# First weight turned by transposing transfers, and squares of tile 0 made by ScalarE, in a ternary-weight attention and feed-forward layer

**Trace summary.** How to read it: one execution, slowest core, us unless ns; L and a number is a source line. 1 busy time by engine, 2 the same in 40 slices (tenths; PEclk the granted TensorE clock), 3 DMA queues, 4 the chain that set the end, 5 groups by cost and what they waited for, 6 DMA issues and landing times.

```text
span 1143.6 us, 16757 instructions; the slowest of 8 cores (1136.4 to 1143.6 us)
## 1 busy us (share of the span) xinstructions
PE 1070.5 (94%) x5733; PEld 509.8 (45%) x5733; DVE 596.6 (52%) x936; ACT 422.5 (37%) x761; POOL 15.7 (1%) x33
## 2 busy tenths in 40 slices
PE   3888966988999999999999999999999999999997
PEld 1333334533445444544445444454445444444443
DVE  4888898767443543444434444344444554445333
ACT  5677787624431243213432144212431143114300
POOL 0000000010000000000000000000000000000000
PEclk9998875999999999999999999999999999999999
DMA  8444468355123311141121410251103310221011
GB/s 254 138 140 142 135 183 224 113 153 180 39 39 91 111 38 19 38 147 38 38 54 58 130 37 1 56 166 38 38 19 92 130 38 1 75 73 38 1 53 58
DMA packets 27382, 97.63 MB, mean 85 GB/s; under 512 B 3469, under 2 KB 3725, under 8 KB 27300
## 3 DMA queue, kind: packets, MB, share of 16 engines
q1 hardware_dynamic: 23332, 84.23, 22.4%
q0 software_dynamic: 3728, 12.25, 5.8%
q10 hardware_dynamic: 240, 0.07, 0.0%
HBM read 87.79 MB, written 17.31 MB: 92 GB/s over the span
## 4 chain that ended last, share of the span: by engine, by line
PE 86%; DVE 6%; issue 5%; DMA 2%; ACT 1%; DVEq 0%; ACTq 0%; POOLq 0%; SPq 0%
PE fcb L440 37%; PE pjp L452 35%; PE pjp L503 2%; PE xp L452 1%; PE xp L492 1%; PE xp L590 1%; PE xp L551 1%; PE fcb L452 1%; DVE r L1117 1%; PE pt L426 1%; DVE below L1167 1%; DVE below L1173 1%; DMA r<-v 1%; DMA xy<-wpj 1%; PE xp L640 0%
## 5 line engine op out<-in xcount | busy, mean ns | idle before, releaser
L440 PE MATMUL fcb<-xnT,Sfc 128*128 128x512 bf16 x2048 | 464.4, 385 | 2.3 <-DVE r L1117 2.1
L452 PE MATMUL pjp<-Spj,r 128*128 128x512 fp8e4 x1920 | 425.7, 381 | 0.0
L440 PEld LDWEIGHTS fcb<-xnT,Sfc 128*128 128x128 bf16 x2048 | 197.8, 99 | 237.7 <-issue 14.6
L1117 DVE TENSOR_TENSOR r<-fcb,rpp 128x512 bf16<-128x512 f32 x256 | 176.2, 689 | 243.0 <-ACT rpp L813 242.7
L452 PEld LDWEIGHTS pjp<-Spj,r 128*128 128x128 bf16 x1920 | 185.5, 98 | 221.6 <-issue 6.6
L813 ACT ACTIVATE rpp<-fcb,hsc 128x512 f32<-128x512 f32 x256 | 175.3, 686 | 221.0 <-PE fcb L440 219.9
L1089 DVE TENSOR_TENSOR xy<-pjp,oscb 128x512 f32<-128x512 f32 x60 | 41.3, 688 | 162.1 <-PE pjp L452 162.1
L804 ACT ACTIVATE xnT<-pt 128x1024 bf16<-128x1024 bf16 x32 | 32.7, 1020 | 140.1 <-PE pt L426 140.1
L787 ACT ACTIVATE lv<-mv,cvecs 128x1 f32<-128x1 f32 x64 | 18.8, 293 | 151.9 <-DVE mv L1062 84.2
L503 PE MATMUL pjp<-identb,tern 128*128 128x128 bf16 x512 | 47.5, 247 | 16.5 <-DVE tern L1177 16.4
L503 PEld LDWEIGHTS pjp<-identb,tern 128*128 128x128 bf16 x512 | 36.9, 111 | 39.3 <-issue 35.5
(11 more groups left out here) (142 smaller groups left out, 588.4 us busy)
## 6 DMA issues: line engine op xcount, KB each, us to landing
out<-xy SPq DMA_DIRECT2D x32, 512.0 KB, 2.9
xy<-x SPq DMA_DIRECT2D x31, 512.0 KB, 4.0
xs<-x SPq DMA_DIRECT2D x29, 512.0 KB, 4.6
xy<-wfc SPq DMA_DIRECT2D x16, 512.0 KB, 3.8
xy<-wpj SPq DMA_DIRECT2D x13, 512.0 KB, 4.4
stg<-wpj SPq DMA_DIRECT2D x11, 512.0 KB, 4.7
stg<-wfc SPq DMA_DIRECT2D x10, 512.0 KB, 3.6
xs<-wpj SPq DMA_DIRECT2D x8, 512.0 KB, 4.9
```

Of the source, the lines that this page charges most:

```text
L440: mm = te.matmul(fcb[n % 3][:, 0:TT], s_fc[:, dci * HF + hc * 128:dci * HF + hc * 128 + 128], xnT[:, dci * TT:(dci + 1) * TT], start=(dci ...
L452: mm = te.matmul(dst, r2[:, hc * TT + s * 128:hc * TT + s * 128 + 128], s_pj[:, hc * D + half * 512: hc * D + half * 512 + 512], start=(hc ...
L1117: ve.tensor_tensor(r2[:, hc * TT:(hc + 1) * TT], fcb[n % 3][:, 0:TT], rpp[n % 2][:], ALU.mult).then_inc(v_r2, 1)
```

**Old kernel.**

| what | before |
|---|---|
| time, median of 3 (lowest to highest) | 1145.41 us (1143.93 to 1147.39) |
| profiled execution: time, span of its slowest core | 1145.17 us, 1143.6 us |
| spans of the eight cores | 1136.4 to 1143.6 us |
| busy share of the span: TensorE, VectorE, ScalarE | 94%, 52%, 37% |
| chain that ended last: TensorE, VectorE, DMA, ScalarE | 86%, 6%, 2%, 1% |
| mean granted TensorE clock, slowest core | 0.971 |

**Reference program.**

```python
def _bitlinear(x, w):                       # w: [out, in]
    scale = clip(mean(abs(w), axis=1), 1e-05, None)      # one per row
    tern  = clip(round(w / scale), -1, 1)                # -1, 0, 1
    return x @ (tern * scale).T

def ffn(x, fast_b, w_fc, w_proj, u, v, gate):   # w_fc [4096,1024], w_proj [1024,4096]
    h = _bitlinear(x, w_fc) + gate * (x @ v.T @ fast_b.T @ u.T)   # rank 16
    r = maximum(h, 0)
    return _bitlinear(r * r, w_proj)

x = x + layernorm(attention(layernorm(x)))      # changes 129 of a core's tokens
x = x + layernorm(ffn(layernorm(x)))            # all tokens
```

**Patch.**

`dma_start_transpose`, issued from SyncE's queue, reads the bf16 tile `tern` in SBUF and writes its eight transposed blocks into `Sfc`, for the 32 units of the first weight. TensorE's `unit` and ScalarE's `evac` are left for the second weight alone. `fc(0, hc)` and the reuse of the three `tern` buffers wait for the transfer's semaphore. For tile 0 the relu uses the scale `thr` in place of `hsc2` (its square), and ScalarE squares the relu's result (`square`); VectorE's square is left for tiles 1 to 7. The transfer of unit m stands in SyncE's program ahead of the load of unit m + 9.

```diff
--- before.py
+++ after.py
@@ -207,6 +207,7 @@
         d_idf = sem("d_idf")
         d_x0 = [sem("d_x00"), sem("d_x01")]
         d_stg = [sem(f"d_stg{i}") for i in range(NSLOT)]
+        d_tr = [sem(f"d_tr{i}") for i in range(3)]
         d_xs = [sem("d_xs0"), sem("d_xs1")]
         d_xr = [sem("d_xr0"), sem("d_xr1")]
         d_out = [sem("d_out0"), sem("d_out1")]
@@ -264,6 +265,7 @@
         p_fc = sem("p_fc")
         a_rl = sem("a_rl")
         v_r2 = sem("v_r2")
+        a_r2 = sem("a_r2")
         p_pj = sem("p_pj")
         v_x1 = sem("v_x1")
         a_x1 = sem("a_x1")
@@ -285,8 +287,13 @@
         def _(sync):
             def wload(n):
 
-                if n >= NSLOT:
-                    sync.wait_ge(v_ab, n - NSLOT + 1)
+                m = n - NSLOT
+                if m >= 0:
+                    sync.wait_ge(v_ab, m + 1)
+                    if m < NFU:
+                        sync.dma_start_transpose(
+                            sfc3[:, :, m * 128:m * 128 + 128], tern[m % 3][:]
+                        ).then_inc(d_tr[m % 3], 16)
                 if n < NFU:
                     src = t_wfc[n * 128:(n + 1) * 128, :]
                 else:
@@ -382,7 +389,7 @@
             piece = lambda t, q: t[q * 128:(q + 1) * 128, :]
 
             gp.dma_start(identb[:], t_id[:, :]).then_inc(d_cst, 16)
-            gp.wait_ge(p_un, NUNIT)
+            gp.wait_ge(p_un, NPU)
             rows(0)
             gp.dma_start(mask[:], t_mw[:, :]).then_inc(d_msk, 16)
             gp.dma_start(msB[:], t_ms[:, :]).then_inc(d_msk, 16)
@@ -430,10 +437,12 @@
 
             def fc(j, hc):
                 n = HCN * j + hc
-                if n > 2:
-                    te.wait_ge(v_r2, n - 2)
+                if 2 < n < HCN + 3:
+                    te.wait_ge(a_rl, n - 2)
+                elif n > 2:
+                    te.wait_ge(v_r2, n - 2 - HCN)
                 if j == 0:
-                    te.wait_ge(a_ev, hc + 1)
+                    te.wait_ge(d_tr[hc % 3], 16 * (hc // 3 + 1))
                 if j == 1 and hc < 3:
                     te.wait_ge((a_osc, v_y, v_y)[hc], (2, 5, 7)[hc])
                 for dci in range(DCN):
@@ -447,8 +456,10 @@
             def proj_part(i, half, lo, hi, dst):
                 j, s = divmod(i, NSUB)
                 for hc in range(lo, hi):
-                    if s == 0 and half == 0:
-                        te.wait_ge(v_r2, HCN * j + hc + 1)
+                    if s == 0 and half == 0 and j == 0:
+                        te.wait_ge(a_r2, hc + 1)
+                    elif s == 0 and half == 0:
+                        te.wait_ge(v_r2, HCN * (j - 1) + hc + 1)
                     mm = te.matmul(
                         dst,
                         r2[:, hc * TT + s * 128:hc * TT + s * 128 + 128],
@@ -495,8 +506,8 @@
 
             def unit(n):
 
-                if n > 1:
-                    te.wait_ge(a_ev, n - 1)
+                if n > NFU + 1:
+                    te.wait_ge(a_ev, n - NFU - 1)
                 te.wait_ge(v_ab, n + 1)
                 for blk in range(DCN):
                     cols = slice(blk * 128, blk * 128 + 128)
@@ -508,7 +519,7 @@
 
                 if q == 0:
                     te.wait_ge(d_idf, 16)
-                    te.wait_ge(v_r2, HCN)
+                    te.wait_ge(a_rl, HCN)
                 if q == 4:
                     te.wait_ge(a_osc, 1)
                 te.wait_ge(v_thr, NFU // GRP + q + 1)
@@ -731,7 +742,8 @@
             low_rank(1)
             te.wait_ge(a_xt, NSUB)
             for n in range(NUNIT):
-                unit(n)
+                if n >= NFU:
+                    unit(n)
                 if n % GRP == 1 and n + 3 < NFU:
                     ut(n // GRP + 1)
                 if 2 <= n < HCN + 2:
@@ -745,12 +757,12 @@
                 if n >= NFU + 16:
                     m = n - NFU - 16
                     if m == 0:
-                        te.wait_ge(a_ev, NFU + 16)
+                        te.wait_ge(a_ev, 16)
                     mm = proj_part(m // 4, 0, m % 4 * 8, m % 4 * 8 + 8,
                                    held[m // 4])
                     if m % 4 == 3:
                         mm.then_inc(p_early, 1)
-            te.wait_ge(a_ev, NUNIT)
+            te.wait_ge(a_ev, NPU)
             for j in range(NTILE):
                 i = NSUB * j
                 if j > 0:
@@ -807,11 +819,20 @@
 
             def relu(j, hc):
                 n = HCN * j + hc
-                if n > 1:
-                    sc.wait_ge(v_r2, n - 1)
+                if 1 < n < HCN + 2:
+                    sc.wait_ge(a_r2, n - 1)
+                elif n > 1:
+                    sc.wait_ge(v_r2, n - 1 - HCN)
                 sc.wait_ge(p_fc, n + 1)
                 sc.activation(rpp[n % 2][:], fcb[n % 3][:, 0:TT], AF.Relu,
-                              scale=hsc2[:, hc:hc + 1]).then_inc(a_rl, 1)
+                              scale=(hsc2 if j > 0 else thr)[:, hc:hc + 1]
+                              ).then_inc(a_rl, 1)
+
+            def square(hc):
+
+                sc.wait_ge(a_rl, hc + 1)
+                sc.activation(r2[:, hc * TT:(hc + 1) * TT], rpp[hc % 2][:],
+                              AF.Square).then_inc(a_r2, 1)
 
 
             def abssum(n):
@@ -824,15 +845,11 @@
 
             def evac(n):
 
-                sc.wait_ge(p_un, n + 1)
-                src = tbank[n % 2].rearrange("p (c t) -> p c t", t=128)
-                dst = (sfc3[:, :, n * 128:n * 128 + 128] if n < NFU else
-                       spj_cols(n))
-                if n < NFU:
-                    sc.activation(dst, src, AF.Copy).then_inc(a_ev, 1)
-                else:
-                    sc.activation(dst, src, AF.Copy,
-                                  saturate=False).then_inc(a_ev, 1)
+                sc.wait_ge(p_un, n - NFU + 1)
+                sc.activation(spj_cols(n),
+                              tbank[n % 2].rearrange("p (c t) -> p c t",
+                                                     t=128),
+                              AF.Copy, saturate=False).then_inc(a_ev, 1)
 
             def out_scale(half):
                 sc.wait_ge(p_osc, 4 * half + 4)
@@ -1001,13 +1018,15 @@
             for n in range(NUNIT):
                 if n + AHEAD < NUNIT:
                     abssum(n + AHEAD)
-                evac(n)
+                if n >= NFU:
+                    evac(n)
                 if n % GRP == 1 and n + 3 < NFU:
                     ut_copy(n // GRP + 1)
                 if n == NFU + 15:
                     out_scale(0)
                 if 3 <= n < HCN + 3:
                     relu(0, n - 3)
+                    square(n - 3)
             out_scale(1)
             for j in range(NTILE):
                 i = NSUB * j
@@ -1156,8 +1175,10 @@
                 if n % GRP == 0 and n >= NFU:
                     group(g)
                 c = n if n < NFU else NFU + g - NFU // GRP
-                if n > 2:
-                    ve.wait_ge(p_un, n - 2)
+                if n >= NFU + 3:
+                    ve.wait_ge(p_un, n - NFU - 2)
+                elif n > 2:
+                    ve.wait_ge(d_tr[n % 3], 16 * (n // 3))
                 if n > 1:
                     ve.wait_ge(v_ab, n - 1)
                 if n < NFU:
@@ -1267,8 +1288,6 @@
             for n in range(NUNIT):
                 if n + 2 < NUNIT:
                     cut(n + 2)
-                if 3 <= n < HCN + 3:
-                    square(0, n - 3)
                 if n % GRP == 0 and n + 4 < NFU:
                     group(n // GRP + 1)
             for j in range(NTILE):
```

**Forecast.** VectorE was taken as the first stage's limit; 19.5 us saved over 32 units, less some 5 us for waits, gave about 14 us gained and 1131 us, range 1122 to 1178 us.

**Outcome.** Faster: a run takes 1.2% less time than it did.

| what | before | after |
|---|---|---|
| time over before | 1 | 0.9881 (0.9858 to 0.9905) |
| time | 1144.82 us | about 1131 us |
| span of the slowest core, profiled execution | 1143.6 us | 1131.9 us |
| mean span of the eight cores | 1140.1 us | 1127.0 us |
| first ternary pass to the 32nd, per unit | 3.68 us | 3.35 us |

The 1131 us are 0.9881 x 1144.82. The plain median of four executions after the change is 1160.31 us (1130.32 to 1286.87), since in two of them the cores of one die ran at a lower granted clock than the others, and those two are left out of the ratio.

A forecast was written before the change was run, and what follows sets the result against it.

The forecast's parts named there:

- The sum: First stage: the square leaving VectorE saves 0.61 us per unit, 19.5 us over 32 units; about 14 us gained after deductions.
- the 5 us: First stage: some 5 us taken off the gain for units waiting for low-rank matmuls or a turned block.
- The step on TensorE: First stage: TensorE, 107.86 of 130 us busy, loses eight small transposes per unit and is not the limit.
- The step on the DMA engines: First stage: DMA time per unit 1.68 us plus 0.84 us for the transfer, 2.5 us in all, under 2.96 us.
- the 6 us that the three buffers leave: Ternary-pass buffers of the first stage: a transfer landing of up to 6 us costs nothing.
- The forecast way to the slower side: First-stage transfers at three times a load's price per byte: 4.2 us DMA per unit, about 1166 us; slower had chance 0.41.
- ScalarE loses an eviction and gains a square, and stays under VectorE.: First stage: ScalarE, 93.94 of 130 us busy before, swaps an eviction for a square and stays less loaded than VectorE.

**Why the prediction was right, and where its terms were off.**

**The main cause.** The kernel became faster because the square of tile 0 left VectorE, which sets the pace of the first stage, the 32 units of the first weight. With the squares moved alone and the turning left to TensorE and ScalarE, the kernel took 1130.55 us (0.9877 of before), against 0.9881 with the whole change. The transposing transfers added nothing on top, and alone they cost 0.73% (1152.63 us). That the two kernels are equal hides two differences that cancel: from VectorE's first ternary pass to its 32nd the squares alone took 101.7 us and the whole change 103.8 us (before: 114.2), and from the 32nd to the 64th 76.8 and 74.1 us (before: 76.8).

**The sum.** The prediction took VectorE as the limit, 0.61 us per square or 19.5 us in 32 units as the gain, and took off some 5 us for units that wait for low-rank matmuls or turned blocks: 14 us, 1131 us. The measured time is about 1131 us, and both terms came out near their size. Of the 32 squares 26 lie between the first ternary pass and the 32nd, 15.9 us of VectorE. VectorE's waits for low-rank matmuls in that stretch grew from 6.4 to 11.5 us, by 5.1 us. The difference of 10.8 us compares with 10.4 us measured. The other six squares are 3.7 us, of which 2.7 us came out behind the 32nd pass. The two make 13.1 us of the 13.6 us by which the time fell. So direction, cause and the kind of wait were right. The size of the 5 us was luck: the prediction worked it out from no row. It also gave "faster" a chance of 0.51 only; the gain of 1.2% is small but clear of the noise (ratio 0.9858 to 0.9905).

**What the prediction did not see: why VectorE waits.** Once per group of four units TensorE comes 2.1 us early to the turning of the low-rank factor, which needs a small VectorE result. The clock then falls to 1.2 GHz, the next eight matmuls take 3.25 us in place of 1.90 us, the low-rank matmuls behind them are late, and VectorE waits 1.66 us. That the slow matmuls make the loss is seen in the kernel before: of two groups with the same wait of 2.18 us on TensorE, the one whose clock fell made VectorE wait 1.43 us, the other not at all. With TensorE doing its ready matmuls ahead of that turning, the changed kernel's waits went from 11.5 to 2.3 us, the time per unit from 3.35 to 3.04 us, and the kernel took 1120.39 us; the same edit took the kernel before to 1137.85 us. So the wait was worth about 11 us in the changed kernel and 6 to 7 us in the one before.

**The step on TensorE: "loses eight small transposes per unit and is not the limit".** It is not the limit by work, but the turning had kept it busy. On the slowest core, over the six groups between 50 and 130 us, it had waited 11.5 us in all and the clock had fallen at three; after the change it waited 12.6 us over six groups and the clock fell at every one. With the transfers alone it waited 2.73 us at each group, the matmuls ran at half rate for two rounds (3.59 us per eight), the granted clock averaged 0.75 between 28 and 128 us against 0.95 before, and the pace rose from 3.68 to 3.98 us per unit. With the order mended, the transfers alone took 1139.63 us and not 1152.63. This is how a step that only removes work from TensorE made the kernel slower. What decides whether the clock falls after one wait and not after another of the same length stays open.

**The step on the DMA engines: 1.68 us per unit plus 0.84 us for the transfer.** The transfer took some 1.8 us of all sixteen engines, about twice a load's price per byte (6.7 to 7.1 us per MB against 3.1 to 3.3), so the sum is 3.5 us per unit and not 2.5, and the DMA share of the stage rose from 0.47 to 0.99. It did not decide: the landing took 4.3 us in the median (the longest 6.7), under the 6 us that the three buffers leave, the slowest core's VectorE waited for no turned block before 132 us, and with the order mended the pace went on to 3.04 us with the DMA share at 1.06. The forecast way to the slower side (three times the price, 4.2 us per unit, VectorE waiting for turned blocks) was met part of the way in price and not in its effect.

**"ScalarE loses an eviction and gains a square, and stays under VectorE."** True (80.3 us busy against 93.3 in 117 us), and this is what the transfers are worth, but only later. With the squares alone ScalarE goes round in 3.24 us without a pause and sets the pace; while the group wait held the changed kernel at 3.35 us, the relief could not be seen. With the low-rank turning moved behind the ready matmuls in both, the kernel with transfers took 1120.39 us and the one without 1133.84 us. That is 13 us for the transfers, or 10 us against the best kernel without them (1130.55 us), where the change as made gave none.

**What stays open.** The second stage became shorter only where both halves of the change are in (74.1 and 73.6 us from the 32nd ternary pass to the 64th, against 76.6 to 76.8 us in all the others). Six squares of tile 0 fall into that stretch, 6 x 0.61 = 3.7 us of VectorE, but moving the squares alone did not shorten it. ScalarE's load may be what held it back: there TensorE waited 10.0 us in that stretch for ScalarE to empty the banks of the turning, and VectorE 3.2 us for TensorE's turning and 0.8 us for ScalarE's sums, where before TensorE had no such wait and VectorE waited 1.2 us. With the whole change TensorE waited much the same, 9.6 us, but VectorE only 0.6 us for the turning. This fits in part, and no run separates it.

**What to carry to other kernels.**

Taking work off the engine that sets the pace pays only as far as the next wait in the loop: add up that engine's waits over all groups beside its work, before and after, and do not go by the one group that looks cleanest. Taking work off TensorE can make a kernel slower where it makes TensorE wait before matmuls that others need; put the work that is ready ahead of the instruction that has to wait, and look at the granted clock of the stretch before and after. Run each half of a combined change alone: here one half carried all of the gain, and the other had a value that showed only once a different wait was gone.

**What the runs showed of the hardware that was not expected.**

- A transposing transfer of 256 KB from SBUF to SBUF took about 1.8 us of all sixteen DMA engines (an estimate from the packet records: 6.7 to 7.1 us per MB against 3.1 to 3.3 for the float32 loads), and landed in 4.3 us. Its records are packets of 256 bytes, some 1,000 for a transfer.
- The granted clock fell from 1.00 to 0.50 after waits of TensorE of 2.13 and 2.73 us at every group after the change and with the transfers alone. In the kernel before, with the same instructions and the same wait of 2.18 us, it fell at one group (66.95 us) and not at the next (82.76 us).
- The column of the granted clock reads 1.00 in the first 50 us of the program even where eight matmuls take 3.59 us, the half rate; the durations tell more than the column there.
- A DMA share of 0.99 to 1.08 in a stage does not say that the DMA engines set its pace: the stage went from 3.35 to 3.04 us per unit with the same transfers. Shares above 1 show that the records of packets overlap.
